# Graph network kernel: the second layer's running column sums issued as two chains of 128 elements instead of one of 256

**Profiler page.** How to read it: one execution, slowest core, us unless ns; L and a number is a source line. 1 busy time by engine, 2 the same in 40 slices (tenths; PEclk the granted TensorE clock), 3 DMA queues, 4 the chain that set the end, 5 groups by cost and what they waited for, 6 DMA issues and landing times.

```text
span 3727.5 us, 48586 instructions
## 1 busy us (share of the span) xinstructions
PE 1935.1 (52%) x12759; PEld 1357.4 (36%) x12759; DVE 2658.3 (71%) x4886; ACT 1467.7 (39%) x3308; POOL 2676.3 (72%) x2616
## 2 busy tenths in 40 slices
PE   1000000000002488888875799999982577777773
PEld 1000000000002355555554577666651344554452
DVE  6487778777876588888886455555554588888886
ACT  1233333333333178888776143334331122222222
POOL 7777777777774377777772577777775777777774
PEclk9999999999999699999996699999995788888885
DMA  7133333333322145555554222222221222222221
GB/s 204 30 117 104 103 103 111 104 104 100 107 91 73 35 164 178 176 191 190 180 176 170 61 79 78 77 76 77 77 75 34 53 70 76 75 74 72 75 72 34
DMA packets 173134, 376.83 MB, mean 101 GB/s; under 512 B 83175, under 2 KB 100366, under 8 KB 161349
## 3 DMA queue, kind: packets, MB, share of 16 engines
q1 hardware_dynamic: 60932, 170.28, 12.9%
q0 software_dynamic: 92624, 96.64, 12.7%
q10 hardware_dynamic: 19440, 108.67, 7.4%
HBM read 155.60 MB, written 219.59 MB: 101 GB/s over the span
## 4 chain that ended last, share of the span: by engine, by line
POOL 55%; issue 25%; DVE 10%; PE 5%; DMA 3%; ACT 1%; DVEq 1%; POOLq 0%; SPq 0%; ACTq 0%
POOL ring_big L552 50%; PE ps L827 4%; POOL rows_big L592 3%; DVE rows_big L1272 3%; POOL er_edges L563 2%; DVE ring_big L1094 1%; DMA rows_big<-dst_rows,bound_i 1%; DVE wz L1072 1%; DMA run_tab<-rows_big 1%; DVE rows_big L1250 1%; DVEq L79 1%; DMA idx<-in_src 0%; ACT rows_big L646 0%; DMA rows_big<-run_tab,end_i 0%; ACT rows_big L672 0%
## 5 line engine op out<-in xcount | busy, mean ns | idle before, releaser
L552 POOL DMA_INDIRECT ring_big<-x_tab,idx x1620 | 1653.2, 1021 | 581.8 <-issue 491.6
L827 PE MATMUL ps<-gauss,rows_big 125*128 125x320 bf16 x8100 | 1202.2, 313 | 306.3 <-DVE rows_big L1072 277.4
L827 PEld LDWEIGHTS ps<-gauss,rows_big 125*128 125x128 bf16 x8100 | 820.6, 102 | 687.6 <-DVE ring_big L1094 252.3
L552 POOL DMA_INDIRECT ring_big<-in_x,idx x810 | 801.7, 990 | 249.1 <-issue 246.7
L646 ACT COPY rows_big<-dec_run 128x1170 f32<-128x1170 f32 (+1 forms) x180 | 444.9, 2472 | 1120.6 <-DVE dec_run L1202 1119.9
L839 PE MATMUL ps<-diag,ones 128*128 128x256 f32 (+1 forms) x4 | 2.0, 608 | 1156.7 <-DVEq L1347 1156.7
L827 PE MATMUL ps<-er_mx,wz 125*128 125x320 bf16 x3240 | 478.3, 312 | 152.7 <-DVE wz L1072 148.7
L672 ACT ACTIVATE rows_big<-ring_big,gauss 128x64 f32<-128x64 f32 x1944 | 468.0, 334 | 155.1 <-DMA run_tab<-rows_big 111.3
L827 PEld LDWEIGHTS ps<-er_mx,wz 125*128 125x128 bf16 x3240 | 327.1, 102 | 303.8 <-DVE ring_big L1094 133.4
L1094 DVE COPY_PREDICATED ring_big<-mask,ps 128x192 f32<-128x192 uint8 (+2 forms) x1080 | 399.3, 370 | 41.7 <-DVE ring_big L1093 0.5
L839 PEld LDWEIGHTS ps<-diag,ones 128*128 128x128 f32 x4 | 1.0, 311 | 1157.1 <-DVEq L1347 1157.1
(11 more groups left out here) (249 smaller groups left out, 1730.6 us busy)
## 6 DMA issues: line engine op xcount, KB each, us to landing
run_tab<-rows_big SPq DMA_DIRECT2D x36, 2304.0 KB, 8.8
run_tab<-rows_big ACTq DMA_DIRECT2D x45, 1188.0 KB, 4.4
run_tab<-rows_big ACTq DMA_DIRECT2D x45, 594.0 KB, 3.1
rows_big<-in_edge_attr SPq DMA_DIRECT2D x45, 576.0 KB, 3.7
ring_big<-x_tab,idx POOLq DMA_INDIRECT x1620
run_tab<-rows_big ACTq DMA_DIRECT2D x45, 576.0 KB, 2.9
run_tab<-dec_run SPq DMA_DIRECT2D x9, 2304.0 KB
ring_big<-in_x,idx POOLq DMA_INDIRECT x810
```

Source lines behind the costliest of these rows:

```text
L552: nc.gpsimd.indirect_dma_start(ring[:, s, j, 0:D], None, x_tab[l], bass.IndirectOffsetOnAxis(ap=idx[:, s, j:j + 1], axis=0)).then_inc(gath ...
L827: last = nc.tensor.matmul(ps[:, BANK0[l][q] + c - c0, 0:NB * D], hot(l, s)[:, a, c * P:(c + 1) * P], split(l)[:, t, a * NB:(a + 1) * NB, : ...
```

**Timings so far.**

| what | value |
|---|---|
| median of three runs | 3723.37 us |
| profiled execution, its own time / span of the trace | 3729.29 us / 3727.5 us |
| VectorE busy | 2658.3 us (71%), 4886 instructions |
| GpSimd busy | 2676.3 us (72%) |
| TensorE matmul busy | 1935.1 us (52%) |
| ScalarE busy | 1467.7 us (39%) |
| column sums L1272, 612 of them in `rows_big` | 290.7 us, 475 ns each |
| VectorE busy in 1500 to 1600 us of the trace (second layer) | 84.58 us of 100 |
| ScalarE / GpSimd / TensorE busy there | 82.17 / 77.13 / 81.28 us |
| granted TensorE clock there | 0.91 |

**Computes.**

```python
def _L1_gnn_ref(feat, pseudo, src, dst, W_fc, mu, inv_sigma, bias):
    h = (feat @ W_fc.T).reshape(N, K, out)              # K = 4 kernels
    diff = pseudo[:, None, :] - mu[None, :, :]
    g = jnp.exp(jnp.sum(-0.5 * diff * diff * inv_sigma[None] ** 2, axis=-1))
    for k in range(K):
        msg = h[:, k, :][src] * g[:, k:k + 1]
        rst = rst + jax.ops.segment_sum(msg, dst, num_segments=N)
    return rst + feat + bias

x = _layernorm(x + _L1_gnn_ref(x, edge_attr_3, src, dst, ...), axis=-1)
```

**Patch.** Each step of the sum over a group, one `scalar_tensor_tensor` over 256 elements, becomes two over 128: half 0 holds kernels 0 and 1, half 1 kernels 2 and 3. Each half waits for its own predecessor only. The one-hot tiles and the picks stay behind both halves of a step. The copy of the last row into `row_tail` waits for the second half. The count of marks in a turn grows by one per step.

```diff
-                summed = picked = None
+                summed, picked = [None, None], None
                 for j in range(G):
                     if j == 0:
                         dve.wait_ge(scanned[1], g + 1)
-                    else:
-                        step.need(summed)
-                    ins = v.scalar_tensor_tensor(rows[:, j, :], row_tail if j == 0 else rows[:, j - 1, :],
-                                                 keep[:, bass.ds(g * G + j, 1)], rows[:, j, :], ALU.mult, ALU.add)
-                    summed = step.mark(ins)
+                    for h in range(2):
+                        half = slice(h * 2 * D, (h + 1) * 2 * D)
+                        if j:
+                            step.need(summed[h])
+                        ins = v.scalar_tensor_tensor(rows[:, j, half], row_tail[:, half] if j == 0 else rows[:, j - 1, half],
+                                                     keep[:, bass.ds(g * G + j, 1)], rows[:, j, half], ALU.mult, ALU.add)
+                        summed[h] = step.mark(ins)
                     if j < 2 * NT and j % 2 and hot_three:
                         ins = hot_tile(1, s3, j // 2)
...
-                step.need(summed)
+                step.need(summed[1])
                 v.tensor_copy(row_tail, rows[:, G - 1, :]).then_inc(scanned[1], 1)
...
-                    step.enter(it, U * (G + 2 * (NB - 1) + 2))
+                    step.enter(it, U * (2 * G + 2 * (NB - 1) + 2))
```

**Predicted.** It took the second layer as bound by a ring of store, ScalarE multiply and four VectorE groups per turn of five; +67 us of groups less 9 us of waits gave about +58 us, hence 3781 us, range 3752 to 3812.

**Outcome.** The kernel now needs 2.3% more time.

The changed kernel takes 3809.44 us (median of four, 3797.31 to 3814.76) against 3721.86 us (3720.04 to 3725.24): ratio 1.023, 95% interval [1.0204, 1.0255], 87.6 us slower. The forecast was 3781 us, range 3752 to 3812: right in direction, near the upper end of the range, the slowdown a third too small.

A forecast was written before the change was run, and what follows sets the result against it.

The forecast's parts named there:

- halving the elements does not halve the time: VectorE's column sums: 256 elements hold the engine 0.39 us, 128 hold it 0.26, so two halves take 0.52.
- strongest rival: The 0.39 us of a sum is mostly stall, so two halves cost one; about 3720 us; within 0.2% had chance 0.04.
- no dependency wait to hide: Second layer's sums: the copy behind each sum already separates neighbouring chains, leaving hardly any wait; 0.66 us a step.
- The cost of one group, +1.8 us: VectorE, per group: fifteen steps with another instruction between add 1.9 us; the last three, bare, give back 0.1.
- 37 of 45: Second-layer groups whose VectorE time lies on the path: 5 + 8 x 4 = 37, four per turn of five.
- ring of row slots: Second layer: three row slots tie store DMA, ScalarE's multiply and VectorE's sums; one turn of five groups takes 81.7 us.
- its turn: Five second-layer groups, 81.7 us: 9.5 until the multiply, 13.0 multiply, four groups of some 14.8 each, nothing left over.
- sum of 58 us: Whole kernel: predicted slowdown, +67 us from the groups on the path and -9 us from shrinking matmul waits.
- 9 us of TensorE waits: VectorE's waits for matmuls, 24.2 us in 17 waits, would shrink by about 0.5 us each: -9 us.
- 67: Second layer: +1.8 us per group on 37 groups of the path, +67 us.

**Why the forecast held in direction and missed a third of the size.**

**Main cause: the split doubles a fixed cost of VectorE in 15 of 18 steps, in 42 of 45 groups (the 43rd has 10 such steps, the last two none).** From its start to the start of the next instruction, a sum over 256 elements held VectorE 0.39 us; two sums over 128 hold it 0.53 us. A step with a pick behind the sums went from 0.66 to 0.79 us. From first sum to last copy the 45 groups took 538.7 us before and 620.8 after, +82.1 us, and the second layer as a whole grew by 82.2 us (716.8 to 799.0) in the two profiled executions, whose spans differ by 79.7. The medians differ by 87.6 us, ratio 1.023 [1.0204, 1.0255]; the 5 us between are not explained, and the four runs after spread over 17 us.

**That halving the elements does not halve the time: right.** The forecast took 1.0 ns per element and the rest as fixed, hence 0.26 us for a half. The trace has two halves in 0.53 us. So its strongest rival, that two halves cost what one sum did and the kernel stays at about 3720 us, is out. The Trainium skill, page Vector Engine (DVE) Microarchitecture Reference, section 5.2, gives about 1.04 ns per column and about 75 ns per instruction after overlap. This case's trace agrees with the slope; for this instruction the fixed part is more, 0.39 - 0.27 = 0.12 to 0.13 us, and the measurement decides: with the page's 75 ns, 640 steps (42 x 15 + 10) would give 48 us as an estimate, where the groups grew by 82. Whether the fixed part lies in the engine or in its queue, which also has a wait for each half, the runs do not separate; values of the waits from registers are not it, as the groups grow by 86.4 us with the loop written out, where these values are constants.

**That there was no dependency wait to hide: right.** One chain of dependent sums does leave idle time (0.52 us from start to start in the layer's last group, where another instruction behind the sum starts after 0.39), but here picks and tiles already filled it in 15 of 18 steps. With only the last three, bare steps split, the kernel took 3713.75 us against 3710.31, ratio 1.0003 [0.9992, 1.0013]. In the layer's last group, all bare, 17 steps take 8.82 us whole and 9.01 us split: the overlap of the two chains pays there for the doubled fixed cost, and nothing is left over as a gain.

**The cost of one group, +1.8 us: right.** Measured 82.1 / 45 = 1.82 us on average, and 1.91 us in each of the 42 groups with all their tiles and picks.

**The number of groups that pay, 37 of 45: wrong, and worth about 8 x 1.8 = 15 us.** The forecast put the 7 us idle gap of VectorE in each turn down to a ring of row slots (the store of a slot's rows, then ScalarE's multiply into it, 22 us), which one group in five would fill for nothing. In seven of the eight gaps between turns it is the branch of VectorE's own loop: its queue executes the branch, and the next record comes 6.7 to 7.7 us (before) and 6.9 to 8.1 us (after) later, with no wait shown. The multiply that the ring waits for had by then ended 0.6 to 1.6 us earlier before, and 3.2 to 5.0 us earlier after. The Trainium skill, page Runtime: NRT & Kernel Launch, section Instruction fetch mechanics, says that a taken branch to a target outside the current window forces a fetch by DMA before execution can go on. The trace agrees as far as it goes: in all 14 cases VectorE's queue came back 1.8 us after the start of an 8 KB packet on the instruction queue, and where the branch was not taken, at the loop's end, no such packet came before VectorE went on. The gaps behind taken branches did not shrink as the groups grew, 70.1 us before and 72.1 after; the one at the loop's end, where the sum follows the multiply by 0.4 us, did, from 8.2 to 5.3 us.

The forecast also read its turn too full. It divided what the wait for the store (9.5 us) and the multiply (13.0 us) left of the 81.7 us by four, 14.8 us a group with nothing left over. In the trace of the kernel before, the multiply that starts at 1474.07 ends at 1487.07, and the sum that needs its rows starts 2.4 us later (VectorE was busy until 1488.1, and the rest is put down to TensorE):

```profile
1489.44 0.48 DVE L1272 SCALAR_TENSOR_TENSOR rows_big<-ring_big,keep,rows_big 128x256 f32<-128x256 f32 x1 [1.33 <-PE ps L827]
```

From there to the next store of the slot, at 1546.31, the four groups take 56.9 us, 14.2 each. So the ring had slack in the kernel before, and the starts show it where the period of a turn does not.

The ring does exist, right below. With VectorE's loop written out, the kernel before took 3690.20 us (ratio 0.9941 [0.9924, 0.9958]) and the changed one 3752.21 us (1.0113 [1.0090, 1.0137]). There the sum follows the multiply by 0.4 us at every turn, the gaps shrink by 21.5 us over the layer under the split, and the split costs 62 us instead of 86. The forecast's sum of 58 us describes, nearly, that kernel and not the one at hand.

**The 9 us of TensorE waits to be given back: wrong, 0 came back.** Those waits were 24.2 us in 17 cases before, and 28.6 us in 30 after. The gaps between groups inside a turn stayed, 99.9 and 100.8 us. With the one-hot tiles issued earlier in the changed kernel, the last of them five steps, the waits named TensorE fell to 12.3 us, and the kernel took 3786.69 us, ratio 1.0208 [1.0191, 1.0225], not told apart from 1.023. A wait of 0.5 to 0.9 us before a group is mostly VectorE's queue at its own work, whoever is named as releaser.

Together: 67 + 15 = 82 us, the measured growth of the layer. Both misses went the same way, so they did not cancel; that 3809 us still lies within the forecast's range, by 3 us, is owed to the range's width. What stays open is why the instruction packet starts only 4.9 to 6.3 us after the branch; the store of the group is in flight at that moment, but whether it delays the fetch was not tried.

**What to carry to other kernels.**

Splitting a dependent chain into two side by side is meant to gain the idle time between dependent instructions, so look at the starts: where another instruction already stands in the gap, the split just pays the fixed cost twice, here 0.13 us a step. Before counting which share of a loop's work lies on the path, follow the largest idle gap in the chain of waits to the record just before it: here the gap behind the engine's own taken branch was in series with all its groups, and the gap that ended on ScalarE's multiply was not. When two explanations give the same period, the period is no evidence for either.

**What the runs showed of the hardware that was not expected.**

- A taken loop branch on VectorE was followed by 6.7 to 8.1 us without a record, ended 1.8 us after the start of an 8 KB packet on the instruction queue; the gap between the groups on either side of it was 9.5 to 11.0 us at each of the seven branches taken, in both kernels. Writing the loop out shortened the gaps between turns by 10.5 us in all in one kernel and 31.2 us in the other, since behind the branch another wait stood ready, and the kernels by 20 and about 43 us.
- Dependent sums follow each other in 0.52 us in the last turn, which is written behind the loop (17 in 8.82 us), but three took 1.73 us inside the loop, 0.63 us from start to start, where each wait's value comes from a register. The line below shows these three. With the loop written out, so that these values are constants, the 45 groups of the kernel before were 11.1 us shorter.

```profile
1729.50 1.73 DVE L1272 SCALAR_TENSOR_TENSOR rows_big<-rows_big,keep 128x256 f32<-128x256 f32 x3
```
